# A selective scan in a fused transformer: the sum over states taken one step later, from a third product buffer

## The edit

There is a third product buffer, in the part of the tile of zeros that this stage doesn't read; a clear of a result table in memory reads that tile earlier, so GpSimd waits once for its end. TensorE adds the product of step s-2 in its turn s, where it added that of step s-1. The two decay buffers alternate over the steps that use them, rather than over all steps. VectorE does the gate of a tile between the product of step 8t+11 and the scan of step 8t+10; it was after the scan of step 8t+9.

```diff
-    seen = [m.s3[:, i, 0:2 * WIDE] for i in range(2)]
+    seen = [m.s3[:, 0, 0:2 * WIDE], m.s3[:, 1, 0:2 * WIDE], m.zeros[:, P:P + 2 * WIDE]]
...
-                                           seen[s % 2][:, e * width[g]:(e + 1) * width[g]], start=False,
+                                           seen[s % 3][:, e * width[g]:(e + 1) * width[g]], start=False,
...
-                if s:
-                    add_y(s - 1)
+                if s >= 2:
+                    add_y(s - 2)
...
+            add_y(len(steps) - 2)
             add_y(len(steps) - 1)
...
-                    to = decay[s % 2]
-                    if s >= 2:
-                        act.wait_ge(scanned, s - 1)
+                    j = multiplied.index(s)
+                    to = decay[j % 2]
+                    if j >= 2:
+                        act.wait_ge(scanned, multiplied[j - 2] + 1)
...
+            pool.wait_ge(m.y_cleared, 16)
...
-                if s >= 2:
-                    pool.wait_ge(summed, s - 1)
-                nc.gpsimd.tensor_tensor(both(seen[s % 2], width[g]), both(state[s % 3], width[g]),
+                if s >= 3:
+                    pool.wait_ge(summed, s - 2)
+                nc.gpsimd.tensor_tensor(both(seen[s % 3], width[g]), both(state[s % 3], width[g]),
...
-                    rate, inflow = decay[s % 2][:, 0:w], at_psum(s, width[g])
+                    rate, inflow = decay[multiplied.index(s) % 2][:, 0:w], at_psum(s, width[g])
...
+                if s >= PAIRS and s % PAIRS == 2:
+                    gate(s // PAIRS - 1)
                 scan(s)
-                if s >= PAIRS and s % PAIRS == 1:
-                    gate(s // PAIRS - 1)
             gate(len(steps) // PAIRS - 1)
```

## The computation

```python
delta = softplus(xp[..., :1] * dt_w[:, 0] + dt_b)
Bp, Cp = xp[..., 1:DS + 1], xp[..., DS + 1:]
dA = exp(delta[..., None] * -exp(A_log))
dB = delta[..., None] * Bp[:, :, None, :] * x[..., None]
def step(h, inp):
    dA_t, dB_t, C_t = inp
    h = dA_t * h + dB_t
    return (h, einsum('bdn,bn->bd', h, C_t))
y = scan(step, h0, ...) + x * D_skip
y = y * silu(z)
```

## Where the time went without the edit

| | |
|---|---|
| median of 3 runs | 1677.73 us (1674.03 to 1681.0) |
| profiled execution | 1685.31 us, span 1683.5 us |
| granted TensorE clock, mean | 0.879 |
| TensorE matmuls busy | 1386.1 us, 82% of the span |
| VectorE busy | 826.4 us, 49% |
| ScalarE busy | 591.6 us, 35% |
| GpSimd busy | 558.3 us, 33% |

### Profiler output for the unedited kernel

One profiled execution on the slowest core, in us unless ns is written; L12 is line 12 of the kernel. 1 busy time (PEld: TensorE's weight loads), 2 busy tenths in 40 slices (PEclk: granted clock), 3 DMA queues, 4 the chain that ended last, 5 costly groups with the idle time before them and its releaser, 6 DMA issues. The chain is left out here.

```text
span 1683.5 us, 23569 instructions
## 1 busy us (share of the span) xinstructions
PE 1386.1 (82%) x7921; PEld 955.8 (57%) x7982; DVE 826.4 (49%) x2032; ACT 591.6 (35%) x1358; POOL 558.3 (33%) x669
## 2 busy tenths in 40 slices
PE   7998998777777775788849989899889957679998
PEld 4766675333343354677737768666656544446555
DVE  2122225668888858444443439623330559964222
ACT  2444346754545411233320124451332123333233
POOL 1000001279887800556558236200002046740000
PEclk9999998889999985799955679999879975867999
DMA  7111108000000020699922100020000200000000
GB/s 265 47 48 34 50 2 336 1 0 0 1 0 1 0 78 27 182 292 294 282 74 59 46 1 2 10 92 1 0 26 0 100 1 2 2 2 1 0 1 27
DMA packets 57655, 100.53 MB, mean 60 GB/s; under 512 B 13251, under 2 KB 35892, under 8 KB 55132
## 3 DMA queue, kind: packets, MB, share of 16 engines
q1 hardware_dynamic: 37212, 79.71, 13.8%
q0 software_dynamic: 9408, 9.65, 2.4%
q10 hardware_dynamic: 10944, 9.97, 1.7%
HBM read 78.81 MB, written 26.38 MB: 62 GB/s over the span
## 5 line engine op out<-in xcount | busy, mean ns | idle before, releaser
L1055 PE MATMUL ps<-s,ident 128*128 128x345 f32 (+1 forms) x384 | 145.9, 504 | 36.5 <-POOL s L1148 36.0
L1055 PEld LDWEIGHTS ps<-s,ident 128*128 128x128 f32 x384 | 69.2, 196 | 86.3 <-POOL s L1148 59.5
L1148 POOL TENSOR_TENSOR s<-s,wa 128x690 f32<-128x690 f32 (+1 forms) x64 | 106.5, 1672 | 18.9 <-DVE s L1184 17.3
L1576 PE MATMUL ps<-big 128*128 128x128 f32 x616 | 86.2, 284 | 23.8 <-DMA big<-in_experts 17.0
L1576 PEld LDWEIGHTS ps<-big 128*128 128x128 f32 x616 | 75.9, 194 | 33.5 <-DVE big L1638 18.0
L1093 ACT ACTIVATE s<-big,small 128x340 f32<-128x340 f32 (+1 forms) x120 | 65.1, 591 | 82.2 <-DVE s L1184 52.1
L1547 POOL DMA_INDIRECT big<-x_rows,block_idx x80 | 81.9, 1023 | 32.0 <-POOL idle L1546 24.6
L897 POOL TENSOR_TENSOR xn<-s 128x1104 f32<-128x1104 f32 x2 | 5.0, 2521 | 263.5 <-SPq L93 263.5
L292 PE MATMUL ps<-big,wa 128*128 128x256 f32 (+1 forms) x352 | 86.3, 405 | 3.0 <-DVE h L2559 2.3
L187 PE MATMUL ps<-pick,ident_bf 128*128 128x512 bf16 x182 | 71.2, 429 | 12.8 <-POOL big L2125 5.4
L405 ACT ACT_TABLE_LOAD x15 | 19.2, 1283 | 171.8 <-PEq L93 171.8
(11 more groups left out here) (347 smaller groups left out, 3222.1 us busy)
## 6 DMA issues: line engine op xcount, KB each, us to landing
big<-in_experts SPq DMA_DIRECT2D x80, 256.0 KB
y_rows<-zeros SPq DMA_DIRECT2D x1, 13824.0 KB, 38.1
big<-in_experts SPq DMA_DIRECT2D x80, 128.0 KB
y_rows<-big ACTq DMA_DIRECT2D x76, 128.0 KB
wa<-in_w SPq DMA_DIRECT2D x8, 1024.0 KB, 4.9
wb<-in_pick SPq DMA_DIRECT2D x1, 2048.0 KB, 13.5
wa<-in_fc_q SPq DMA_DIRECT2D x2, 1024.0 KB, 5.9
wb<-in_mw SPq DMA_DIRECT2D x1, 2048.0 KB, 8.0
```

Source lines behind the costliest of these rows:

```text
L1055: ins = nc.tensor.matmul(m.bank(Y, width[g]), m.ident[:, :], seen[s % 2][:, e * width[g]:(e + 1) * width[g]], start=False, stop=i == PAIRS ...
L1148: nc.gpsimd.tensor_tensor(both(seen[s % 2], width[g]), both(state[s % 3], width[g]), c_rows[:, 2 * i:2 * i + 2, 0:width[g]], ALU.mult).the ...
L1576: ins = nc.tensor.matmul(m.ps[:, to:to + P], w[r][:, half * D + k * P:half * D + (k + 1) * P], xt[r][:, k * P:(k + 1) * P], start=k == 0, ...
```

## Measured

New time over old: 0.9963, so close to no change.

The changed kernel took 1673.91 us (median of 20 runs, 1666.5 to 1683.95), the kernel before 1680.76 us (20 runs, 1674.03 to 1686.31). The ratio is 0.9963 with a 95% interval of 0.9947 to 0.9979: faster by 0.37%, which is 6.2 us and about half of what was forecast (the two medians lie 6.85 us apart). The profiled execution has a span of 1671.6 us, against 1683.5 us before.

A forecast was written before the change was run, and what follows sets the result against it. Three engines one step apart, none with much to spare, bound the scan stage. Changeovers 7, first 50 us 3 and gate waits 4 made 14 us, counted as 12 for GpSimd's cap: 1665.5 us, range 1656 to 1677.

The forecast's parts named there:

- the changeovers between groups: Scan stage, 400 to 450 and 500 to 525 us: VectorE is short by 14.5 us; half, 7 us, comes back.
- the clock granted to the whole kernel: Whole kernel: the forecast's sum has no term for it; a low clock is mentioned only for the first 50 us.
- the decay buffers' earlier release: Scan stage: ScalarE gets its decay buffer one to two steps earlier; no separate size given.
- the later sum finds its product there: TensorE's queue: it takes a sum whose product is ready, so spreads no longer start behind 1.5 us of waiting sums.
- the small waits after each gate: Scan stage, TensorE's queue before the skip product: a third of the 13.1 us of waits, giving 4 us.
- GpSimd nearly full: Quiet stretches: GpSimd, busy 24.47 of 25 us, caps the gain, so 12 us are counted of 14.
- the first 50 us: Slow start of the scan stage: holds about half of VectorE's 34.0 us of waits for spreads; 3 us gained.
- The rival, about 1682 us through the gate's wait and unbroken row chains: Scan stage: gate waits some 0.5 us in 12 tiles, row spreads stay chained to GpSimd; no chance of its own given.

## Afterwards

### Why the prediction was wrong in size

The forecast was 1665.5 us from 1677.73 us, a gain of 12 us. Measured over 20 runs each, the medians went from 1680.76 to 1673.91 us, and the ratio 0.9963 (interval 0.9947 to 0.9979) makes that a gain of 6.2 us. The direction held, and so did the mechanism in the main outside the changeovers; the time lay in the stated range of 1656 to 1677 us, but the gain forecast was about double. Two terms were off: the changeovers between groups, and the clock granted to the whole kernel, which the sum put at nothing.

The scan stage runs 12 tiles of 8 steps; in two of them, the changeovers, TensorE and ScalarE also prepare the rows of B and C for the next group of sequences, and four others are quiet, with nothing beside their steps.

**The main cause of the gain is TensorE taking the sum over states one step later.** With the sum put back to one step after its product and everything else of the change kept, the scan stage took 270.3 us instead of 250.9 us, and the kernel 1.0053 times the time before. With the gate put back and the later sum kept the stage took 251.65 us, against 259.7 us before the change. With the old decay buffers it took 248.8 us, so the decay buffers' earlier release, on which the forecast also counted, gave nothing. A sum that is one step old waits for GpSimd's product, and the next spread of B stands behind it in TensorE's queue. The forecast said that the later sum finds its product there. That is too strong: TensorE still waits 2.0 to 2.2 us for GpSimd in a quiet tile, against 3.2 us before. But each wait is for an older product and ends before VectorE needs the spread behind it. In a quiet tile VectorE's 0.88 us of idle time, 0.77 us of it waits for spreads, went to none, and the tile from 17.4 to 16.2 us. Of these 1.2 us 0.8 came with the late sum and its third buffer (the tile took 16.6 us with the gate at its old place) and 0.4 with the gate's move. What the third buffer would give with the sum left one step old was measured only with the gate moved, where it and the decay buffers took 6.0 us off a stage of 276.3 us; before the change GpSimd waited 3.1 us in all for a free product buffer.

**The forecast that the quiet stretches had almost nothing left to give (4 us for the small waits after each gate, and GpSimd nearly full) was somewhat too low.** The ten tiles outside the two changeovers gave 10.8 us: 3.9 us in the first tile (3 were forecast for the first 50 us) and 6.9 us in the other nine. The cap was where it was said to be: VectorE and GpSimd are now both busy 16.21 of 16.21 us in a quiet tile.

**The step that failed is the one on the changeovers between groups: "with the sums out of the way I take back half, 7 us".** The two changeover tiles went from 25.86 to 27.75 us and from 24.64 to 24.75 us, 2.0 us the wrong way; with the tiles behind them, which hold the last rows, the loss is 1.0 us. Before the change TensorE's sums had waited for GpSimd only 0.73 us in both tiles together, against 3.2 us in one quiet tile, so there was hardly a wait to take away. As the timeline reads, a changeover is held by TensorE and ScalarE going back and forth over the one PSUM bank for rows, 0.86 us per row (a matmul of 0.32 us and a wait of 0.54 us for ScalarE's copy), with the whole sum of 1.55 us in series behind them. The change made the sum older but left it in that place, so nothing was saved. Two runs bear on this. With each half of the sum between two row spreads the two changeovers with the tiles behind them got 6.1 us shorter and the stage fell to 244.8 us; where the granted clock was alike (the first changeover and the tile behind it) the gain was 1.1 and 0.9 us, so the chain is supported but its size was overrated. With ScalarE's decays ahead of its row copies VectorE's waits for decays fell from 13.1 to 1.4 us, its waits for TensorE's spreads rose from 23.3 to 36.6 us, and the stage stayed at 250.6 us. The Trainium skill, Perfetto Trace Analysis, section Optimizing Tensor Performance, has independent groups of matmuls rotate through different PSUM banks so that the copy out of one overlaps the next. The trace shows what one bank costs: 0.54 us of idle TensorE per row. That a second bank would shorten the changeovers is not shown; the kernel has all eight in use here.

**Why the first changeover tile got slower by 1.9 us** is seen but not isolated. In the changed kernel TensorE idled for 2.38 us before its second row spread of that tile, waiting for a copy that itself waited for GpSimd's product, and its granted clock stood at 0.50, the lower of its two levels, from 411 to 413 us, so that the skip product took 1.59 us against 0.96 us before, and the sum behind it 2.16 against 1.55 us. In every run with the later sum (five more) that tile took 26.7 to 27.7 us.

**The rival, about 1682 us through the gate's wait and unbroken row chains, was right in half of its mechanism.** The row spreads did stay chained: the first copy of the first changeover started only when GpSimd's product was done, 1.9 us after its row spread. The gate did not wait in the quiet tiles, and in two others only 0.5 and 0.3 us. The gate's move alone, in the kernel before, was clearly bad: the stage took 276.3 us and the kernel 1.0082 times the time before, since TensorE's spread of B then stood behind a skip product that waited 1.94 us for the gate.

**The granted clock is the term that the forecast put at nothing, and it hid a part of the gain.** The stage's 8.8 us appear in the kernel's time as 6.2 us, and as 0.9972 in a second timing. In that second timing the changed kernel's 12 runs had a median mean granted clock of 0.877, the kernel before's 29 runs on the same chip 0.883. At 0.880 they took 1671.68 us and 1683.16 to 1684.87 us, at 0.881 1670.94 and 1679.62 us: 9 to 13 us apart. The lower clock took back about 8 us of that, an estimate from the slope of time against clock within a kernel, 1.2 to 1.4 us per 0.001. The traces account for the stage's 8.8 us; what lies above that at an equal clock is not accounted for. With the gate put back the kernel had measured 0.9894, better than the change as a whole; its 4 runs had clocks of 0.882 to 0.887, and at an equal clock it was no faster (1668.22 and 1668.59 us at 0.884, against 1666.5 us). Why the changed kernel was granted less clock stays open. The forecast's 12 us for the stage alone were too many, whatever the clock did.

### What to carry to other kernels

An engine that works in order and serves two consumers should not meet a young dependence. Give the accumulation one more buffer and take it a step late, and the time-critical work behind it is no longer held; here that was worth 0.8 of the 1.2 us gained in each quiet tile. A move that helps behind such slack can cost without it: at full clock the moved gate made a quiet tile 0.7 us longer alone and 0.4 us shorter with the late sum. So parts of a change should be judged together. Before booking a gain in a stretch, look whether the operation really waits there, or merely takes its own time in a chain, where a later turn saved nothing here. And before comparing two kernels by a fraction of a per cent, compare their runs at an equal granted clock, and read the change itself in its own stage.

### What the runs showed of the hardware

Time and mean granted clock of TensorE go together within one kernel: 0.873 came with 1683.95 us and 0.884 with 1666.5 us in 20 runs of the changed kernel, and the slope was 1.2 to 1.4 us per 0.001. Two kernels need not get the same clock: the medians on one chip were 0.883 before and 0.877 after the change. One kernel, unchanged, had stages behind the scan that differed by 3.8 us between two profiles, and kernels with the same instructions there by up to 14.0 us, 13.5 us of it in TensorE's busy time (908.6 and 895.1 us over equally many records), while the other engines' busy times agreed within 3 us. A wait that vanishes from one engine's name can return under another's in full, as with ScalarE's decays put ahead of its row copies in the changeovers: 11.7 us fewer for ScalarE's decays, 13.3 us more for TensorE's spreads, and the stage 0.3 us shorter.
